# Two bit operations and one select of a lookup, moved to other steps of VectorE's order

### What does this kernel compute?

```
x = layernorm(x + attention_0(x))     # 32 query heads, 8 key heads, rope, sink, masked softmax
x = layernorm(x + ffn_0(x))           # its weights: w = lut[idx], idx in 0..15
x = layernorm(x + attention_1(x))
x = layernorm(x + ffn_1(x))           # ternary weights
# lut[idx]: idx has 4 bits; 8 candidates lut[2j] + bit0 * (lut[2j+1] - lut[2j]),
# of which 7 selects by the bits 1, 2 and 3 leave one
```

### What was edited?

Select 5 moves from the end of step 7 to step 0 of the next unit, ahead of the rope shuffle; select 6 moves from there to just behind the shuffle, ahead of select 7. Bit 2 moves from step 3 to the end of step 2, behind select 1. Bit 0 of the next chunk moves from step 7 to step 6, behind select 4. No operation is added or taken away.

```diff
                     if st == 0 and before:
-                        select(u - 1, 6)
+                        select(u - 1, 5)
                     if st == 0 and this:
                         rope_swap(NBLOCK * u + 2, full)
                     if st == 0 and before:
+                        select(u - 1, 6)
                         select(u - 1, 7)
                     if not this:
                         continue
...
                     if st == 2:
                         rope_swap(NBLOCK * u + 3, half)
                         select(u, 1)
-                    if st == 3:
                         take_bit(2)
                     if st == 4:
...
                     if st == 6:
                         select(u, 4)
-                    if st == 7:
-                        select(u, 5)
                         take_bit0(u + 1, b + 1)
```

### What did one profiled run look like?

One profiled execution on the slowest core, in us unless ns is written; L12 is line 12 of the kernel. 1 busy time (PEld: TensorE's weight loads), 2 busy tenths in 40 slices (PEclk: granted clock), 3 DMA queues, 4 the chain that ended last, 5 costly groups with the idle time before them and its releaser, 6 DMA issues. The chain is left out here.

```text
span 2924.3 us, 43340 instructions
## 1 busy us (share of the span) xinstructions
PE 2580.7 (88%) x12524; PEld 1960.3 (67%) x12524; DVE 2049.9 (70%) x3597; ACT 1613.6 (55%) x3757; POOL 1197.7 (41%) x1068
## 2 busy tenths in 40 slices
PE   4899989989899898998968899992999999699998
PEld 3677667667676676766746676772676776488886
DVE  2788878878788787887866777764776676345544
ACT  2777666766667676766644333231666676442331
POOL 2666665756667666566642100000000000154443
PEclk9999999999999999999989999996999999899999
DMA  3211212122212212222122111112000000110000
GB/s 104 65 49 52 66 51 57 51 60 55 56 55 55 60 48 59 56 50 66 45 91 82 52 48 43 44 48 104 1 1 1 0 1 1 39 48 15 14 1 29
DMA packets 91564, 133.07 MB, mean 46 GB/s; under 512 B 11712, under 2 KB 49088, under 8 KB 90432
## 3 DMA queue, kind: packets, MB, share of 16 engines
q1 hardware_dynamic: 91328, 130.29, 15.8%
HBM read 59.86 MB, written 19.01 MB: 27 GB/s over the span
## 5 line engine op out<-in xcount | busy, mean ns | idle before, releaser
L827 DVE TENSOR_TENSOR b_pT_lo<-T,b_pT_hi 128x512 fp32r<-128x512 f32 x512 | 329.0, 682 | 113.9 <-ACT b_pT_hi L704 111.9
L780 DVE TENSOR_REDUCE b_mx<-S 128x2 f32<-128x1024 f32 x256 | 311.5, 1217 | 88.5 <-PE S L436 88.5
L673 ACT ACTIVATE b_probs<-S,b_nm 128x512 f32<-128x512 f32 x512 | 350.7, 699 | 0.0
L450 PE MATMUL T<-ident,b_probs 128*128 128x128 f32 x2048 | 273.4, 277 | 33.6 <-ACT b_probs L673 18.5
L450 PEld LDWEIGHTS T<-ident,b_probs 128*128 128x128 f32 x2048 | 241.9, 143 | 81.0 <-issue 44.6
L704 ACT CAST b_pT_hi<-T 128x512 fp32r<-128x512 f32 x512 | 274.5, 587 | 36.9 <-PE T L450 31.1
L467 PE MATMUL O<-b_pT_hi,b_v 128*128 128x512 f32 x512 | 225.0, 439 | 27.7 <-DVE b_pT_lo L827 27.6
L502 POOL TENSOR_TENSOR b_rope_x<-b_rope_x,b_cos 128x512 f32<-128x512 f32 (+1 forms) x98 | 160.2, 1634 | 179.3 <-DVE b_rope_s L808 179.2
L467 PE MATMUL O<-b_pT_lo,b_v 128*128 128x512 f32 x512 | 205.7, 402 | 0.0
L1532 POOL TENSOR_TENSOR e_o_lo<-e_o,e_o_hi 128x512 fp32r<-128x512 f32 x16 | 20.4, 1278 | 416.2 <-ACT e_o_hi L1595 416.2
L436 PE MATMUL S<-b_kl,b_qs 128*128 128x512 f32 x512 | 182.2, 437 | 0.0
(11 more groups left out here) (238 smaller groups left out, 7376.2 us busy)
## 6 DMA issues: line engine op xcount, KB each, us to landing
b_qs<-b_rope_h SPq DMA_DIRECT2D x130, 128.0 KB, 2.3
b_qs<-b_rope_l SPq DMA_DIRECT2D x130, 128.0 KB, 2.3
d_q_raw<-in_w_ternary SPq DMA_DIRECT2D x96, 128.0 KB, 2.0
b_idx<-in_idx SPq DMA_DIRECT2D x33, 260.0 KB, 2.7
b_kh<-b_rope_h SPq DMA_DIRECT2D x66, 128.0 KB, 2.3
b_kl<-b_rope_l SPq DMA_DIRECT2D x66, 128.0 KB, 2.3
w<-b_wsel SPq DMA_DIRECT2D x32, 260.0 KB, 2.1
ffn_lo<-w SPq DMA_DIRECT2D x10, 768.0 KB, 4.2
```

Source lines behind the costliest of these rows:

```text
L450: last = nc.tensor.transpose(s.T[:, i, P * t:P * (t + 1)], probs[:, head % 2, t, P * kt:P * (kt + 1)], s.ident[:])
L673: last = nc.scalar.activation(probs[:, h % 2, t, :], s.S[:, 2 * ((st - 1) % 2) + i, :], ACT.Exp, bias=nm[:, h % 2, t:t + 1], scale=SCALE, ...
L780: nc.vector.reduce_max(mx[:, st % 2, :], s.S[:, 2 * (st % 2):2 * (st % 2) + 2, :], AX.X).then_inc(mx_done, 1)
L827: nc.vector.tensor_tensor(pT[1][:, i, :], s.T[:, i, :], pT[0][:, i, :].bitcast(F32), ALU.subtract).then_inc(t_lo, 1)
```

### How long did it take before?

| | |
|---|---|
| measured, median of 3 | 2934.77 us |
| profiled execution, its own time | 2926.13 us |
| its span | 2924.3 us |
| TensorE matmul busy | 2580.7 us (88%) |
| VectorE busy | 2049.9 us (70%) |
| ScalarE busy | 1613.6 us (55%) |
| GpSimd busy | 1197.7 us (41%) |
| mean granted TensorE clock | 0.966 of full speed |

### What happened to the run time?

Run time went up by 3.8%.

The changed kernel takes 3044.4 us (median of 4 runs, 3042.29 to 3052.68) against 2934.55 us before: 1.0378 of the time, 95% interval 1.0352 to 1.0403, or 110 us more. The profiled execution spans 3043.1 us. Nearly all of the difference between the two profiled executions (3043.1 against 2924.3 us) lies in the first attention: there the last select begins on VectorE at 1614.6 us, against 1500.8 us before, 113.8 us later.

The account below looks back on a forecast made before the run. The prediction took TensorE, busy most of the time and waiting for VectorE's split of v in step 3, as the bound. 32 units x 1.2 us = 38 us, about 40 with small terms, gave 2974 us, range 2946 to 3000.

Parts of the forecast that it names:

- Bit 2 lies on TensorE's path, and GpSimd beside it stretches it to 1.1 to 1.5 us: Between select 1 and the split of v: bit 2, 0.42 us in step 3, meets GpSimd's rope product and takes 1.1 to 1.5 us.
- TensorE's wait grows by nearly as much, 32 x 1.2 = 38 us: Step 3, wait for the split of v, about 1.5 us each: grows by nearly bit 2's time, 38 us over 32 units.
- Bit 0 in step 6 and the second select behind the shuffle cost up to 0.3 us a unit, partly absorbed: Full step 6 and step 0 on VectorE: bit 0 and the second select may cost up to 0.3 us a unit, partly absorbed.
- The small terms together: Bit 0 in step 6 and the second select in step 0: they take the sum from 38 to about 40 us.
- The selects, in the same small term: Step 0: a second select behind the shuffle, counted with bit 0 at up to 0.3 us a unit, partly absorbed.
- The relief of step 7 gains nothing: Step 7 loses a select and bit 0 (0.41 us), but VectorE then waits 0.92 us for TensorE's scores in step 0 anyway.
- The way to a faster kernel that I named: Maxima and low halves 0.5 us earlier, bit 2 absorbed: 32 x 0.4 us off, about 2922 us; faster by over 0.2%: 0.06.

### Why was the prediction right in its direction and wrong in its size?

I forecast 2974 us (2946 to 3000), slower; the change measured 3044.4 us against 2934.55. The main cause of the 110 us is bit 2 in step 2: moved alone it costs 77 us. It is stretched by a GpSimd operation (1.5 us in most units, 0.42 before) on a path where TensorE already waits, and the longer wait brings TensorE's granted clock down (36.0 us more busy time for the same matmuls with this move alone). The rest comes from bit 0 in step 6 (29 us alone) and the selects of step 0 (21 us alone); the three alone sum to 127 us, so they overlap a little.

- **Bit 2 lies on TensorE's path, and GpSimd beside it stretches it to 1.1 to 1.5 us: held in the main.** It took 1.5 us in 20 of 32 units, 0.8 us in 8 and 0.4 us in 4; at its old place it took 0.42 us in most. In those 8 units, select 1 ahead of it is the one that stands behind GpSimd, at 2.1 to 2.2 us. With bit 2 alone moved, but ahead of the shuffle, bit 2 took 0.46 us in units where GpSimd had little to do, and 1.17 or 2.23 us beside its low halves of the weights.
- **TensorE's wait grows by nearly as much, 32 x 1.2 = 38 us: about right for that wait, but the wrong end of the sum.** The wait for the split of v went from 47.9 to 81.1 us, by 33.2 us. The step that failed is to let the price end with the wait: the sum has no term for the clock. At these waits the granted clock fell to 0.50: stretches under 0.95 rose from 16 to 33 (those that begin at this wait from 9 to 23), and TensorE's busy time in the first attention from 1309.50 to 1347.81 us, 38.3 us for the same matmuls. Four useless matmuls put in the middle of that wait brought the changed kernel from 3044.4 to 3019.5 us, and the kernel with bit 2 alone from 77 us over the kernel before to 36 us over it.
- **Bit 0 in step 6 and the second select behind the shuffle cost up to 0.3 us a unit, partly absorbed: wrong.** The small terms together stood in the sum at some 2 us; I did not look at what GpSimd runs in step 6. In one unit of four it is a 2.86 us operation on 128 x 1024; bit 0 then took 2.62 us, and TensorE waited 2.50 us for the output sums. That wait makes 26.5 us over the first attention, 1.0 us before. Moved alone, bit 0 cost 29 us, with no more low clock in all than before.
- **The selects, in the same small term: too small as well.** Select 7, now the second select behind the shuffle in step 0, runs beside GpSimd's product and takes 1.59 us in place of 0.74. Over 32 units that would be 27 us; about half of it is absorbed, as moving the selects alone cost 21 us, of which 13.4 lie in the first attention of the profiled execution.
- **The relief of step 7 gains nothing: held.** VectorE's idle time ahead of the maxima of step 0 was 48.4 us over the first attention, and 47.9 us before; it waits there for TensorE's scores with or without the two operations. The way to a faster kernel that I named, maxima and low halves half a microsecond earlier, did not show: TensorE's wait for low halves grew, from 25.0 to 34.2 us.

The sum of what the traces show for the first attention: 33.2 us wait for the split of v, 25.5 us wait for the output sums, 9.2 us wait for the low halves, 4.5 us wait for probabilities and 38.3 us of slower matmuls make 110.7 us, of the 113.8 us by which the last select came later.

### What carries over to other kernels?

When an operation moves in VectorE's order, read what GpSimd runs at the new place in every kind of unit: what is 0.4 us in one step was 1.5 or 2.6 us in another, and the path behind it pays the difference. Where TensorE already waits for that path, a longer wait can have a second price, the matmuls that follow at the lower granted clock; here it was 38.3 us beside 33.2 us of longer wait. A few useless matmuls in the wait show about how much of a loss that is, without touching the order under test.

### What did the runs show of the hardware that was not expected?

- A wait of TensorE of 3.02 us was followed by 6 us at a granted clock of 0.50, in which eight 128 x 128 transposes took 1.91 us, not 1.03. With four matmuls in the middle, leaving waits of 0.92 and 0.91 us, the clock stayed at 1.00 in one unit; in another, with waits of 1.06 and 0.92 us, it still fell to 0.50.
- The length of the last wait alone does not tell whether the clock falls. In the changed kernel a wait of 2.36 us that ended at 946.90 us was not followed by a fall; one of 2.36 us that ended at 749.50 us was, with 0.50 from 751 to 753 us.
- A bit operation of 0.41 us that began 0.53 us after the start of a 2.86 us operation of GpSimd lasted 2.62 us, to 0.29 us past its end. A select beside a 2.35 us operation of GpSimd and the 0.60 us copy behind it lasted 2.47 us, to 0.61 us past the copy's end, in place of 0.72.
- The later sublayers, whose code does not change, took 1424 to 1440 us between the start of the last select and the end in the profiled executions of these kernels. Differences of that size, some 16 us, are better read in the stretch that the change touches.
